# A gated cross-attention layer: another order on all engines up to tile 6, and a last tile in column halves

## The chip, the cores and the metric

The kernel runs on one core of a Trainium2 chip. The core has five engines with instruction streams of their own: TensorE (PE: matmuls, with weight loads in a row PEld of their own), VectorE (DVE), ScalarE (ACT), GpSimd (POOL) and SyncE (SP, which here only issues DMAs). Each works through its stream in the order written and waits at semaphores. The metric is the device time of one execution in microseconds: 838.71 us before the change, the median of 3 runs (838.13 to 838.92).

## The reference

A cross-attention to 77 context rows with a tanh gate, and a gated feed-forward network whose weights and inputs are rounded to a blockwise 4-bit grid, each added to `x` (8 x 512 x 512):

```
def fp4_quant_dequant(x):                  # blocks of 16 along the last axis
    scale = max(max|x| / 6, 1e-12)         # per block
    q = GRID[searchsorted(MID, |x / scale|)] * sign(x) * scale
def fp4_linear(x, w):
    return einsum('bsk,nk->bsn', fp4_quant_dequant(x), fp4_quant_dequant(w))

kp = ctx @ Wk.T ;  vp = ctx @ Wv.T + bv ;  qp = layernorm(x) @ Wq.T + bq
att = softmax(qp @ kp.T / sqrt(512)) @ vp @ Wo.T + bo
x = x + tanh(g_xattn) * att
y = layernorm(x)
h = silu(fp4_linear(y, w_gate)) * fp4_linear(y, w_up)      # 1408 wide
out = x + tanh(g_ffn) * fp4_linear(h, w_down)
```

## The kernel before

`x` is 32 tiles of 128 rows, four to a batch. Before the tiles can run, the weights are made ready: the products of Wk with Wq and of Wv with Wo (`key_product`, `vo_product`, `value_product` on PE), and the rounding of w_gate and w_up (eleven pieces of two row blocks, `gu_...`) and of w_down (four pieces, `down_...`). Rounding one piece takes four engines in turn: VectorE finds the maxima of the blocks (`gu_tops`) and makes scales and reciprocals (`gu_scales`), GpSimd divides (`gu_divide`), ScalarE squares (`gu_squares`), VectorE rounds (`gu_round`), GpSimd multiplies the scale back (`gu_times`). The result is kept as two f16 parts, high and low, and is turned either on PE (`gu_turn`, with `gu_subtract` for the low part) or by transposing DMAs from SyncE (`move_gu`, `move_down`), for which ScalarE makes the high part (`gu_high_of`) and GpSimd the low one (`gu_low_of`). One power of two over all of w_gate and w_up is needed before any scale can be folded: VectorE takes the maximum (`gu_top_of`), PE turns it (`top_turn('gu')`), VectorE makes the power (`power_of`), PE spreads it over the partitions (`power_spread`), VectorE takes it (`gu_power`). The same is done for w_down with 'd', and for values and keys later.

A tile t goes through attention (`att_turn`, `att_scores`, `softmax`, `exps`, `att_values`, `values`), then row statistics (ScalarE's and GpSimd's `x_stats`), normalisation (`x_apply`), rounding of its input (`x_scales`, `x_divide`, `x_squares`, `x_round`, GpSimd's `x_times`, ScalarE's cast `x_high`, VectorE's `x_low`) and a transposing DMA (`x_turn`, into x_T). PE's gate and up products `gate_up(t, c, m)` take column chunk c of 512, 512 and 384; ScalarE's `gate_silu` and VectorE's `hidden(t, c)` make h from them. h is rounded in two parts of 1024 and 384 columns (`h_scales`, `h_divide`, `h_squares`, `h_round`, `h_times`, `h_high`, `h_low`), turned (`h_turn`) and multiplied by w_down (`down(t, g)`, 33 matmuls of 512 columns). `finish(t)` adds the result to the row tile and `store(t)` writes it out. `ln1_stats(b)` and GpSimd's `ln1(b)` are the layer norm of a whole batch of four tiles ahead of its attention.

Each matrix product is done in f16 as high x high, high x low and low x high. PSUM has eight banks of 512 f32 columns; `take(bank, ...)` makes PE wait until the last user of a bank is done.

The order of the work is written out by hand, engine by engine: up to tile 6 as a list of calls in each engine's program, from tile 7 on in a loop with the same pattern for each tile. Nothing else sets it. The lists and the end are what changes.

## Time and profile before

| | |
|---|---|
| median of 3 runs | 838.71 us (838.13 to 838.92) |
| the profiled execution | 838.92 us, span 837.1 us |
| PE busy | 820.6 us, 98% of the span |
| VectorE, ScalarE, GpSimd busy | 659.0, 459.2, 391.3 us |
| granted TensorE clock, mean | 0.996 |

The span is from the first to the last instruction; what is left of the execution's own time, 1.8 us, lies around it. Busy times are those of instructions; the idle time of an engine before an instruction stands in brackets behind it, with what ended it. Each engine's timeline merges neighbouring instructions of one line and shape into a row with a count (x16). PE's f32 matmuls are two instructions each.

### The profile page before, as it was taken

What the parts mean: (1) busy time and instruction counts of PE and PEld (TensorE: products, weight loads), DVE (VectorE), ACT (ScalarE), POOL (GpSimd) and SP (SyncE); (2) the same over time, 40 slices, a digit from 0 to 9 for tenths busy, and PEclk for the clock granted to TensorE, in tenths of its full rate; (3) what the DMA queues carried; (4) which work ended last, traced back from release to release, by engine and by line L of the source; (5) the groups of instructions that cost most, each with busy time, mean ns of one, the idle gap of its engine ahead of it and who ended that gap; (6) DMA issues with size and microseconds to landing.
All of it is one profiled execution on the core that took longest, in us unless ns stands there. A gap on an engine that the chain in (4) does not pass through costs nothing.

```text
span 837.1 us, 11550 instructions
## 1 busy us (share of the span) xinstructions
PE 820.6 (98%) x4049; PEld 412.1 (49%) x4049; DVE 659.0 (79%) x966; ACT 459.2 (55%) x924; POOL 391.3 (47%) x335
## 2 busy tenths in 40 slices
PE   9799999999999999999999999999999999999998
PEld 5456555444554445444544444444544454444443
DVE  4797898899899869786888678876887697877653
ACT  2577766456655575546655566448644755444320
POOL 3489798654434334453334433443344344444321
PEclk9899999999999999999999999999999999999999
DMA  9716623654234325521543255323433253222222
GB/s 316 284 36 160 164 62 72 115 105 113 60 61 129 90 52 112 129 61 25 109 124 65 57 109 125 70 61 85 96 74 61 48 114 80 61 58 53 58 60 73
DMA packets 196897, 79.26 MB, mean 95 GB/s; under 512 B 180595, under 2 KB 181989, under 8 KB 196839
## 3 DMA queue, kind: packets, MB, share of 16 engines
q1 hardware_dynamic: 196839, 78.52, 39.8%
q8 instruction: 32, 0.52, 0.2%
q14 instruction: 26, 0.21, 0.1%
HBM read 22.76 MB, written 8.39 MB: 37 GB/s over the span
## 4 chain that ended last, share of the span: by engine, by line
PE 81%; issue 5%; DVE 4%; ACT 4%; SPq 2%; DMA 2%; POOL 1%; POOLq 0%; ACTq 0%; DVEq 0%
PE banks L1893 54%; PE banks L2014 23%; DMA arena<-in_L_ffn_w_up_dram 1%; DVE arena L1399 1%; SPq L456 1%; ACT unread L913 1%; ACT unread L906 1%; DMA xnT<-xn 1%; PE banks L1887 1%; PE banks L1946 1%; PE banks L1974 1%; PE banks L1973 1%; PE banks L1983 1%; DVE arena L1401 1%; DMA arena<-h_parts 0%
## 5 line engine op out<-in xcount | busy, mean ns | idle before, releaser
L1893 PE MATMUL banks<-wgu_hi,x_T 128*128 128x512 f16 (+1 forms) x1536 | 439.4, 361 | 2.7 <-DVE arena L1553 1.7
L1893 PE MATMUL banks<-wgu_lo,x_T 128*128 128x512 f16 (+1 forms) x768 | 277.5, 361 | 0.0
L2014 PE MATMUL banks<-wd,arena 128*128 128x512 f16 x1056 | 233.8, 379 | 0.5 <-DMA arena<-h_parts 0.5
L1893 PEld LDWEIGHTS banks<-wgu_hi,x_T 128*128 128x128 f16 x1536 | 150.3, 98 | 157.3 <-DVE arena L1553 2.2
L2014 PEld LDWEIGHTS banks<-wd,arena 128*128 128x128 f16 x1056 | 102.8, 98 | 122.4 <-issue 1.5
L646 POOL TENSOR_TENSOR arena<-arena,h_r 128x1024 f32<-128x1024 f32 (+1 forms) x60 | 91.8, 1529 | 113.0 <-DVE h_r L1354 113.0
L646 POOL TENSOR_TENSOR arena<-arena,h_s 128x1024 f32<-128x1024 f32 x64 | 89.2, 1395 | 97.4 <-issue 59.9
L1893 PEld LDWEIGHTS banks<-wgu_lo,x_T 128*128 128x128 f16 x768 | 75.1, 98 | 76.9 <-issue 0.7
L1553 DVE SCALAR_TENSOR_TENSOR arena<-arena,scal,banks 128x512 f32<-128x512 f32 (+1 forms) x90 | 62.2, 691 | 54.5 <-PE banks L1893 35.5
L646 POOL TENSOR_TENSOR xwork<-xwork,x_s 128x512 f32<-128x512 f32 x32 | 33.9, 1058 | 147.2 <-DVE xwork L1401 147.2
L1399 DVE SCALAR_TENSOR_TENSOR arena<-arena 128x384 f32<-128x384 bf16 (+1 forms) x67 | 78.1, 1165 | 28.7 <-ACT arena L842 28.6
L1046 ACT ACTIVATE arena<-banks,scal 128x512 f32<-128x512 f32 (+1 forms) x96 | 61.7, 645 | 57.1 <-PE banks L1893 57.0
L842 ACT ACTIVATE arena<-arena 128x384 bf16<-128x384 f32 (+1 forms) x67 | 54.0, 806 | 28.8 <-POOL arena L646 28.6
L1401 DVE SCALAR_TENSOR_TENSOR arena<-arena 128x384 f32<-128x384 bf16 (+1 forms) x67 | 66.8, 997 | 2.3
L1058 ACT CAST h_parts<-arena 128x1024 f16<-128x1024 f32 x64 | 49.2, 771 | 23.6 <-POOL arena L646 16.1
L1573 DVE TENSOR_TENSOR h_parts<-arena,h_parts 128x1024 f16<-128x1024 f32 x64 | 62.2, 975 | 0.0
L646 POOL TENSOR_TENSOR arena<-arena,valo 128x1024 f32<-128x1024 f32 x22 | 48.9, 2251 | 21.9 <-DVE valo L1354 18.0
L1349 DVE TENSOR_REDUCE h_s<-arena 128x64 f32<-128x1024 f32 (+1 forms) x60 | 52.7, 879 | 0.6
L951 ACT ACTIVATE xwork<-ring,shift,rstd 128x512 f32<-128x512 f32 x29 | 23.6, 814 | 51.0 <-POOL shift L692 50.3
L1052 ACT CAST x_parts<-xwork 128x512 f16<-128x512 f32 x32 | 19.7, 617 | 47.4 <-POOL xwork L646 47.4
L842 ACT ACTIVATE xwork<-xwork 128x512 bf16<-128x512 f32 x29 | 18.2, 628 | 50.0 <-DVE xwork L1528 50.0
L1578 DVE SCALAR_TENSOR_TENSOR ring<-banks,scal,ring 128x512 f32<-128x512 f32 x32 | 23.8, 746 | 24.5 <-PE banks L2014 24.5
(196 smaller groups left out, 1018.6 us busy)
## 6 DMA issues: line engine op xcount, KB each, us to landing
ring<-in_x_dram SPq DMA_DIRECT2D x8, 1024.0 KB, 5.4
out_dram<-ring SPq DMA_DIRECT2D x32, 256.0 KB, 2.3
arena<-in_L_ffn_w_down_dram SPq DMA_DIRECT2D x4, 704.0 KB, 4.1
arena<-in_L_ffn_w_gate_dram SPq DMA_DIRECT2D x5, 512.0 KB, 10.2
arena<-in_L_ffn_w_up_dram SPq DMA_DIRECT2D x5, 512.0 KB, 9.9
ring<-in_L_xattn_Wk_dram SPq DMA_DIRECT2D x4, 256.0 KB, 5.9
ring<-in_L_xattn_Wq_dram SPq DMA_DIRECT2D x4, 256.0 KB, 6.8
wd<-in_ctx_dram SPq DMA_DIRECT2D x1, 1024.0 KB
```

The costliest lines, as they stand in the source:

```text
L646: return e.tensor_tensor(blocks(dst), blocks(src), spread(s), ALU.mult)
L842: return e.activation(c, v, ACT.Square, scale=ROOT)
L1046: e.activation(silu[par][:, 0:n], bank[par][:, 0:n], ACT.Silu, scale=p_gu).then_inc(silu_done, 1)
L1058: e.copy(h_parts[:, PARTS[i]], h_q[:, PARTS[i]]).then_inc(h_hi[i], 1)
L1349: e.tensor_reduce(s, blocks(src), axis=AX_X, op=ALU.max, apply_absolute_value=True).then_inc(*step())
L1399: e.scalar_tensor_tensor(between, square, FLOOR, v, ALU.add, ALU.add).then_inc(*step())
L1401: return e.scalar_tensor_tensor(to, square, FLOOR, between, ALU.add, ALU.subtract)
L1553: e.scalar_tensor_tensor(h_of(t)[:, c0:c0 + n], silu[par][:, 0:n], h_fold, bank[2 + par][:, 0:n], ALU.mult, ALU.mult).then_inc(h_made, 1)
L1573: e.tensor_tensor(h_parts[:, lo], h_q[:, PARTS[i]], h_parts[:, PARTS[i]], ALU.subtract).then_inc(h_lo[i], 1)
L1578: e.scalar_tensor_tensor(xt, down_ps(t)[:, :], out_fold, xt, ALU.mult, ALU.add).then_inc(x2_made, 1)
L1893: ended = e.matmul(at, l, r, start=(i == 0), stop=(i == len(terms) - 1))
L2014: ended = e.matmul(by_k(down_ps(t)[:, :], KD), l, r, start=(k == 0 and i == 0), stop=(k == KH - 1 and i == 2))
```

## The change

Two things. First, in all five programs the calls up to tile 6 stand in another order; no call of them is added or left out. Second, the last tile ends differently: the four transposing DMAs of its h parts wait each for its own signal (the high part's, then the low part's), its down product is done as 66 matmuls of 256 columns into two banks, first all of the left columns, then all of the right, and `finish` and `store` follow for each half.

The list of each engine is long; of each a few lines of the difference:

```diff
 # PE
-            top_turn('gu', top_gu)
             key_product(1)
             key_product(2)
+            top_turn('gu', top_gu)
...
             value_product(3)
+            power_spread('d', pow_d)
+            gu_subtract(7)
             value_product(4)
-            power_spread('d', pow_d)
 # POOL
             x_stats(1)
+            gu_low_of(10)
+            ln1(1)
             x_times(0)
-            gu_low_of(10)
...
             x_times(1)
-            ln1(1)
+            x_stats(3)
             down_times(0)
 # ACT
             gu_squares(10)
...
+            ln1_stats(1)
             prob_copy(0)
-            ln1_stats(1)
 # DVE
+            scale_bo()
             gu_top_of()
-            scale_bo()
...
+            x_low(0)
+            down_scales(3)
+            power_of('d', pow_d)
+            values(0, 3)
 # SP
             x_turn(0)
+            x_turn(1)
             move_values(1)
...
+            store(0)
             h_turn(2)
```

The end:

```diff
+        LAST_BANKS = (4, 5)
 # SP, h_turn(NT - 1)
                     for i, turned in ((0, h_turned), (1, last_turned)):
-                        w.wait_ge(h_lo[i], t + 1)
-                        for p in range(2):
+                        for p, made in ((0, h_hi), (1, h_lo)):
+                            w.wait_ge(made[i], t + 1)
                             cols = slice(p * HID + PARTS[i].start, p * HID + PARTS[i].stop)
                             e.dma_start_transpose(h_T[t % 2][:, cols.start // P:cols.stop // P, :], h_parts[:, cols]).then_inc(turned, 16)
...
-            store(NT - 1)
+            for half in range(2):
+                cols = slice(half * D // 2, (half + 1) * D // 2)
+                w.wait_ge(x2_made, NT + half)
+                e.dma_start(out_rows[NBATCH - 1][:, TILES - 1, cols], x_tile(NT - 1)[:, cols]).then_inc(x_out[(NBATCH - 1) % SLOTS], 16)
 # DVE
+            def finish_half(half):
+                cols = slice(half * D // 2, (half + 1) * D // 2)
+                xt = x_tile(NT - 1)[:, cols]
+                w.wait_ge(down_mm, NT + half)
+                e.scalar_tensor_tensor(xt, bank[LAST_BANKS[half]][:, 0:D // 2], out_fold, xt, ALU.mult, ALU.add).then_inc(x2_made, 1)
 # PE
+            def down_last():
+                t = NT - 1
+                hi, lo = hT[t % 2]
+                w.wait_ge(h_turned, 16 * (NT + 1))
+                for half in range(2):
+                    take(LAST_BANKS[half], (x2_made, NT + half))
+                    rows = slice(half * KD // 2, (half + 1) * KD // 2)
+                    for k in range(KH):
+                        if half == 0 and k * P == SPLIT:
+                            w.wait_ge(last_turned, 32)
+                        for i, (l, r) in enumerate([(hi[:, k, :], wd_hi[:, rows, k, :]), (hi[:, k, :], wd_lo[:, rows, k, :]), (lo[:, k, :], wd_hi[:, rows, k, :])]):
+                            ended = e.matmul(by_k(bank[LAST_BANKS[half]][:, 0:D // 2], KD // 2), l, r, start=(k == 0 and i == 0), stop=(k == KH - 1 and i == 2))
+                    ended.then_inc(down_mm, 1)
```

What this does to the instructions, at the three places that matter most. PE near the start, before: L1922 is `top_turn('gu')`, the 308-column matmuls are key products (those from bqk_col the last of a half), the transposes from ring are `wo_turn`, L1929 is `power_spread('gu')`.

```order
L2146 MATMUL banks<-ident,prob_bytes 128x1 x4
L1922 MATMUL banks<-ident,scal 1x128
L1893 MATMUL banks<-wd,ring 128x308 x8
L1887 MATMUL banks<-ident,ring 128x128 x12
L1929 MATMUL banks<-scal,ones 128x1
```

And in the changed kernel (its lines are numbered some 9 to 22 higher):

```order
L2168 MATMUL banks<-ident,prob_bytes 128x1 x4
L1902 MATMUL banks<-wd,ring 128x308 x8
L1931 MATMUL banks<-ident,scal 1x128
L1896 MATMUL banks<-ident,ring 128x128 x16
L1938 MATMUL banks<-scal,ones 128x1
```

Two key products moved ahead of the turn of the maximum, and the fourth `wo_turn` ahead of the spread.

GpSimd ahead of the down weights, before: var2, rstd2 and shift2 are `x_stats`, var1, rstd1 and shift1 are `ln1`, the 128x1024 subtraction from arena alone is `gu_low_of`, the one into xwork `x_times`, those with h_parts `down_divide` and `down_times`.

```order
L688 TENSOR_SCALAR var2<-var2 128x1
L690 TENSOR_TENSOR rstd2<-var2,neg_half 128x1
L692 TENSOR_TENSOR shift2<-neg_mean2,rstd2 128x1
L646 TENSOR_TENSOR xwork<-xwork,x_s 128x512
L662 TENSOR_TENSOR arena<-arena 128x1024
```

And in the changed kernel:

```order
L690 TENSOR_SCALAR var2<-var2 128x1
L692 TENSOR_TENSOR rstd2<-var2,neg_half 128x1
L694 TENSOR_TENSOR shift2<-neg_mean2,rstd2 128x1
L664 TENSOR_TENSOR arena<-arena 128x1024
L682 TENSOR_SCALAR var1<-var1 128x4
L684 TENSOR_TENSOR rstd1<-var1,neg_half 128x4
L686 TENSOR_TENSOR shift1<-neg_mean1,rstd1 128x4
L648 TENSOR_TENSOR xwork<-xwork,x_s 128x512
```

`gu_low_of(10)` and the three instructions of `ln1(1)` moved ahead of `x_times(0)`.

PE ahead of the first gate product, before: the 512-column matmuls from wd alone are value products 1 to 4 (the last has 104 rows), L1912 is `gu_subtract(7)`, L1922 `top_turn('d')`, L1929 `power_spread('d')`, those from wgu_hi are `gate_up(0, 0, 0)`.

```order
L1893 MATMUL banks<-wd 128x512 x4
L1912 MATMUL banks<-wgu_hi,neg_ident 128x512
L1893 MATMUL banks<-wd 128x512 x4
L1922 MATMUL banks<-ident,scal 1x128
L1893 MATMUL banks<-wd 128x512 x4
L1893 MATMUL banks<-wd 104x512 x4
L1929 MATMUL banks<-scal,ones 128x1
L1893 MATMUL banks<-wgu_hi,x_T0 128x512
```

And in the changed kernel:

```order
L1902 MATMUL banks<-wd 128x512 x8
L1931 MATMUL banks<-ident,scal 1x128
L1902 MATMUL banks<-wd 128x512 x4
L1938 MATMUL banks<-scal,ones 128x1
L1921 MATMUL banks<-wgu_hi,neg_ident 128x512
L1902 MATMUL banks<-wd 104x512 x4
L1902 MATMUL banks<-wgu_hi,x_T0 128x512
```

`power_spread('d')` moved ahead of the last value product, and `gu_subtract(7)` behind the spread.

## Rows read from the trace of the kernel before

**Rows 1.** The page: busy time, clock in 40 slices, weight loads of the down products

```profile
PE 820.6 (98%) x4049; PEld 412.1 (49%) x4049; DVE 659.0 (79%) x966; ACT 459.2 (55%) x924; POOL 391.3 (47%) x335
...
PEclk9899999999999999999999999999999999999999
...
L2014 PEld LDWEIGHTS banks<-wd,arena 128*128 128x128 f16 x1056 | 102.8, 98 | 122.4 <-issue 1.5
```

**Rows 2.** Waits of PE: who for whom, us in total, times, longest

```profile
PE banks L1922 <- DVE scal L1369: 4.9, 1, 4.9
...
PE banks L1893 <- DVE arena L1553: 1.7, 1, 1.7
...
PE banks L1893 <- DVE ring L1553: 1.0, 1, 1.0
```

**Rows 3.** Timeline of PE: start us, us, instruction [idle before <-releaser]

```profile
34.28 0.37 PE L1922 MATMUL banks<-ident,scal 128*1 128x128 f32 x1 [4.88 <-DVE scal L1369]
...
43.56 2.24 PE L1893 MATMUL banks<-wd,ring 128*128 128x308 f32 x8
```

**Rows 4.** Windows: stretch, its length, busy us of each engine, granted clock

```profile
34.30:39.10 4.80, 4.80 (x11) 3.22 (x12) 2.66 (x10) 1.74 (x6) 3.43 (x5) 0.50 0.30 115
```

**Rows 5.** Timeline of DVE to 104 us

```profile
34.14 0.49 DVE L1651 TENSOR_SCALAR h_parts<-h_parts,scal 128x512 f32<-128x512 f32 x1
...
43.18 0.16 DVE L1381 TENSOR_SCALAR scal<-banks 128x1 f32<-128x1 f32 x1 [6.05 <-PE banks L1929]
...
103.19 0.63 DVE L1536 TENSOR_TENSOR x_parts<-xwork,x_parts 128x512 f16<-128x512 f32 x1
```

**Rows 6.** Timeline of POOL, 44 to 102 us

```profile
44.73 19.28 POOL L646 TENSOR_TENSOR arena<-arena,valo 128x1024 f32<-128x1024 f32 x8 [3.86 <-ACT valo L854]
...
89.04 0.19 POOL L688 TENSOR_SCALAR var<-var 128x1 f32<-128x1 f32 x1 [2.37 <-ACT unread L928]
...
98.91 1.06 POOL L646 TENSOR_TENSOR xwork<-xwork,x_s 128x512 f32<-128x512 f32 x1
...
99.92 2.13 POOL L662 TENSOR_TENSOR arena<-arena 128x1024 f16<-128x1024 f32 x1
```

**Rows 7.** Timeline of PE, 102 to 150 us

```profile
102.23 7.03 PE L1893 MATMUL banks<-wd 128*128 128x512 f32 x16
...
109.51 0.39 PE L1893 MATMUL banks<-wgu_hi,x_T 128*128 128x512 f16 x1
...
138.78 0.39 PE L1893 MATMUL banks<-wgu_hi,x_T 128*128 128x512 f16 x1 [1.74 <-DVE arena L1553]
...
149.47 0.39 PE L1893 MATMUL banks<-wgu_hi,x_T 128*128 128x512 f16 x1 [1.00 <-DVE ring L1553]
```

**Rows 8.** Windows around the two ln1 on POOL

```profile
35.50:37.10 1.60, 1.60 (x5) 1.07 (x4) 1.50 (x6) 0.24 (x1) 1.43 (x4) 0.50 0.22 83
...
113.20:117.90 4.70, 4.70 (x23) 2.14 (x22) 4.63 (x4) 3.38 (x5) 4.49 (x3) 1.00 0.00 0
```

**Rows 9.** Timeline of DVE, 135 us to the end

```profile
135.79 2.41 DVE L1536 TENSOR_TENSOR x_parts<-xwork,x_parts 128x512 f16<-128x512 f32 x1 [2.37 <-ACT x_parts L1052]
...
811.92 0.61 DVE L1553 SCALAR_TENSOR_TENSOR arena<-arena,scal,banks 128x384 f32<-128x384 f32 x1 [0.66 <-PE banks L1893]
...
833.85 0.75 DVE L1578 SCALAR_TENSOR_TENSOR ring<-banks,scal,ring 128x512 f32<-128x512 f32 x1 [7.00 <-PE banks L2014]
```

**Rows 10.** Timeline of POOL, 130 to 136 us

```profile
130.50 1.31 POOL L688 TENSOR_SCALAR var<-var 128x1 f32<-128x1 f32 x1 [0.22 <-ACT unread L928]
...
134.05 1.06 POOL L646 TENSOR_TENSOR xwork<-xwork,x_s 128x512 f32<-128x512 f32 x1
```

**Rows 11.** Timeline of PE at the end

```profile
826.53 7.28 PE L2014 MATMUL banks<-wd,arena 128*128 128x512 f16 x33 [0.47 <-DMA arena<-h_parts]
```

**Rows 12.** Timeline of SyncE's queue at the end

```profile
821.79 5.22 SPq L539 DMA_TRANSPOSE arena<-h_parts  x4
```

**Rows 13.** Windows, 180 to 200 us

```profile
180.00:200.00 20.00, 20.00 (x94) 9.05 (x93) 19.33 (x30) 8.11 (x17) 10.76 (x10) 1.00 0.58 154
```

More of the change, by code:

```diff
@@ L1736, in vector_program @@
             hidden(0, 2)
+            hidden(1, 0)
             x_scales(3)
             softmax(1)
-            hidden(1, 0)
             down_round(3)
             hidden(1, 1)
-            hidden(1, 2)
             h_scales(0, 1)
             x_divide(3)
+            sums(1)
             x_round(3)
-            sums(1)
+            values(1, 0)
+            values(1, 1)
+            hidden(1, 2)
+            h_round(0, 0)
+            x_low(3)
             hidden(2, 0)
-            values(1, 0)
-            x_low(3)
             hidden(2, 1)
-            h_round(0, 0)
             h_round(0, 1)
@@ L1754, in vector_program @@
             h_low(0, 0)
-            hidden(2, 2)
-            values(1, 1)
+            values(1, 2)
             h_scales(1, 1)
             h_low(0, 1)
-            values(1, 2)
+            hidden(2, 2)
             h_round(1, 0)
@@ L1768, in vector_program @@
             h_scales(2, 0)
-            x_low(4)
             h_scales(2, 1)
             hidden(3, 1)
+            x_low(4)
+            finish(0)
             h_round(2, 0)
@@ L1774, in vector_program @@
             h_scales(3, 0)
-            values(1, 3)
-            hidden(3, 2)
-            h_scales(3, 1)
-            x_scales(5)
-            h_low(2, 0)
-            x_divide(5)
-            h_low(2, 1)
-            finish(0)
-            finish(1)
-            x_round(5)
-            hidden(4, 0)
-            h_round(3, 0)
-            hidden(4, 1)
-            x_low(5)
-            h_scales(4, 0)
-            h_round(3, 1)
-            value_tops()
-            hidden(4, 2)
+            hidden(3, 2)
@@ L1793, in vector_program @@
+            hidden(4, 0)
+            x_scales(5)
+            x_divide(5)
+            h_low(2, 0)
+            h_low(2, 1)
+            h_scales(3, 1)
+            x_round(5)
+            h_round(3, 0)
+            x_low(5)
+            finish(1)
+            hidden(4, 1)
+            hidden(4, 2)
+            h_round(3, 1)
+            h_scales(4, 0)
+            h_scales(4, 1)
+            value_tops()
+            values(1, 3)
             h_low(3, 0)
-            h_scales(4, 1)
             h_low(3, 1)
-            h_round(4, 0)
@@ L1797, in vector_program @@
-            hidden(5, 0)
             x_scales(6)
             x_divide(6)
+            h_round(4, 0)
+            x_round(6)
+            key_tops()
+            finish(2)
+            hidden(5, 0)
             h_round(4, 1)
-            finish(2)
-            h_low(4, 0)
-            power_of('v', pow_v, KEYS)
-            x_round(6)
             hidden(5, 1)
-            key_tops()
-            x_low(6)
             h_scales(5, 0)
             hidden(5, 2)
-            softmax(2)
-            h_scales(5, 1)
@@ L1812, in vector_program @@
-            x_scales(7)
-            h_round(5, 0)
+            power_of('v', pow_v, KEYS)
+            x_scales(7)
+            x_low(6)
+            x_divide(7)
+            h_low(4, 0)
+            h_round(5, 0)
+            h_low(4, 1)
+            h_scales(5, 1)
+            value_power()
+            softmax(2)
+            h_round(5, 1)
+            value_low(2)
+            finish(3)
+            sums(2)
+            h_low(5, 0)
             power_of('k', pow_k)
-            value_power()
@@ L1816, in vector_program @@
[L1816 to L1818 removed]
+            hidden(6, 0)
             prob_low(2)
[L1820 to L1821 removed]
             x_round(7)
+            hidden(6, 1)
             key_power()
[L1824 to L1826 removed]
             h_scales(6, 0)
+            x_low(7)
             hidden(6, 2)
+            h_scales(6, 1)
             values(2, 0)
[L1830 to L1831 removed]
@@ L2246, in tensor_program @@
             down(1, 1)
-            down(1, 2)
             gate_up(4, 0, 0)
@@ L2252, in tensor_program @@
             gate_up(4, 2, 0)
+            down(1, 2)
             gate_up(4, 2, 1)
@@ L2306, in tensor_program @@
             down(NT - 2, 2)
-            for g in range(NG):
-                down(NT - 1, g)
+            down_last()
 _INS = ["x", "ctx_1024", "g_xattn", "g_ffn", "L0_xattn_Wk", "L0_xattn_Wv", "L0_xattn_bv", "L0_xattn_Wq", "L0_xattn_bq",
```

346 lines of the change are left out of this document (162 added, 184 removed).

## The prediction

> **What bounds the kernel now.** I read the page's busy line first: TensorE (PE) is busy 820.6 of 837.1 us, no other engine over 659 [rows 1]. So the time falls only where PE has a hole, where its matmuls run slowly, or at either end of the program. The list of PE's waits came next: the reader is to see one large hole (4.9 us) and two small ones behind it, of 1.7 and 1.0 us, both for VectorE [rows 2]; the others are shorter, or lie at the very start and in tiles that are not touched. Third came PE's timeline and the granted clock around the large hole. PE stands still for 4.88 us until 34.28 [rows 3], and the clock is at 0.50, the 1.2 GHz level, right behind it: from 34.3 to 39.1 PE is busy 4.80 of 4.80 us, yet does in it what 2.4 us would do at the 2.4 GHz level [rows 4]. All this is the profiled execution: 838.92 us, of which 837.1 are the span and 1.8 lie around it; the median of the runs is 838.71, 0.2 less.
>
> **The change, part by part.**
>
> *A, the start.* PE stands still because top_turn('gu'), which needs VectorE's maximum over all gate and up weights, is ahead of key_product(1) and (2), which need nothing new. The new order swaps them. A key product takes 2.24 us at full clock [rows 3], so PE works from 29.4 to 33.9. The maximum comes later, since scale_bo (0.49 us) is now ahead of it on VectorE [rows 5]: about 34.7 instead of 34.2. The hole shrinks from 4.88 to some 0.8 us, 4.1 gained. I take it that so short a hole leaves the clock up: of the page's forty slices the second alone, which holds the large hole, shows an 8 for the clock, and the slice of the 1.7 us wait shows none [rows 1]. That gives 2.4 more, so PE could be 6.5 us early. VectorE waits 6.05 us until 43.18 for the power that PE spreads [rows 5]; that spread is no longer behind two slow key products, so VectorE starts about 5 us sooner. GpSimd gains less: its wait of 3.86 us before 44.73 [rows 6] goes, less the 0.4 by which one key copy now delays the row statistics on ScalarE, so 3.4.
>
> *B, the first gate product.* PE reaches gate_up(0) at 109.51 [rows 7]. Will it be there 6.5 us sooner? In the new order power_spread('d') and value_product(4) are the last things ahead of it, and the spread needs power_of('d') on VectorE, which now stands behind x_low(0). x_low(0) needs ScalarE's cast of what x_times(0) makes on GpSimd, and that ended at 99.97 before [rows 6]. Two things move it. Earlier: GpSimd's wait until 89.04 is for statistics on the first row tile [rows 6], which hang on PE and ScalarE; between nothing and the 6.5 us of A I estimate 4.3, less than A since ScalarE now does the statistics of the second batch ahead of prob_copy(0). Later: gu_low_of(10), 2.13 us [rows 6], and ln1(1) are now ahead of x_times(0). ln1's three instructions took 1.43 us the first time and 4.49 the second [rows 8]; in the second stretch VectorE was busy 4.63 of 4.70 us with the two-input rounding of the down weights. Where ln1(1) now stands, VectorE has x_round(0), under 2 us of such work, and single-input reductions, so I go by the nearer, quiet row and allow 2.3. Sum: 99.97 - 4.3 + 2.1 + 2.3 = 100.1. From there it is five short instructions of ScalarE and VectorE (the cast, x_low, a down_scales, power_of, values(0,3)), 0.6 to 0.8 us each, going by the 0.63 of x_low(0) [rows 5], 3.6 with the hops between them, and value_product(4), half of 7.03 [rows 7]: gate_up(0) at 107.2. Gain 2.3 of the possible 6.5; bounds 5.4 (all of A, ln1 at 1.43) and -4.2 (nothing of A, ln1 at 4.49).
>
> The Trainium skill (SBUF — State Buffer, Who interferes with whom) says that a VectorE instruction with two SBUF inputs and a GpSimd instruction that reads SBUF exclude each other for a whole instruction. Rows 8 agree: 4.49 against 1.43 us. By that rule, if such VectorE work meets ln1(1) in its new place, x_times(0) would end at 102.3 and the gain of B would be 0.1.
>
> *C, the waits of 1.74 us at 138.78 and of 1.00 at 149.47 [rows 7].* Both are for VectorE's hidden(). The first came late since VectorE waited 2.37 us, until 135.79, for ScalarE's x_high(2) [rows 9], which waited for x_times(2), and that began only at 134.05, behind x_stats(3) from 130.50 on GpSimd [rows 10]. The new order has x_stats(3) ahead of down_times(0), so x_times(2) can begin about 3.5 us sooner; that covers the 1.74, and what VectorE does behind it comes sooner by its 2.37, which covers the 1.00. VectorE hangs on x_low(0) as PE does, so both start from the same shift. Both waits go: 2.7.
>
> The other swaps of A to C I count at nothing: they reorder work of the same amount on engines with idle time, under PE's matmuls. On SyncE x_turn(1) goes ahead of the moves of values and store(0) ahead of h_turn(2); finish(0) is earlier on VectorE too, so nothing waits longer behind it.
>
> *D, the end.* PE waits 0.47 us for the last h transposes [rows 11]. Four of them take 5.22 us of SyncE, 1.3 each [rows 12]. Now each high part goes as soon as ScalarE has made it, while VectorE makes the low one, so the second is issued about one of these 1.3 us sooner, and the 0.47 goes. It can't be more: PE does the down product of the tile before until then. The last 33 matmuls of 512 columns, 7.28 us [rows 11], become 66 of 256: the same columns. If all 33 further weight loads showed, at 98 ns [rows 1] they would cost 3.2; they run beside matmuls of 110 ns, so I take 0. What is left behind PE: the last VectorE instruction shrinks from 512 columns (0.75) to 256; with 0.61 for 384 [rows 9], 0.47: 0.28 gained. The store of the first half lies under the second half's matmuls; the last store, which moves half the bytes, I take as long as before. Sum 0.75; bounds 1.3 and -2.4.
>
> **The sum:** 838.92 - 2.3 - 2.7 - 0.75 = 833.2; less the 0.2 to the median, 833.0.
>
> **The rivals.**
> *All holes go.* x_times(0) is early enough not to hold PE: 4.1 + 2.4 + 2.7 + 0.75 = 10 us, 828.8. For it: PE's work up to tile 3 is the same. Against it: ScalarE and GpSimd have orders of their own, and B's chain runs through both.
> *Given back.* PE comes early to every tile, and the transposed inputs don't: VectorE is busy 19.33 of 20 us from 180 to 200 [rows 13] and has little room to be early. Then A to C end as longer waits in tiles 0 to 5, and D alone is left: 838.0. Against it: between 43 and 136 VectorE waits itself, as at 135.79.
> *Slower.* ln1(1) meets VectorE's rounding in its new place, and the early statistics don't come: x_times(0) ends at 99.97 + 2.13 + 4.49 = 106.6, gate_up(0) is at 113.7, 4.2 late, and PE stands still for longer than in the 4.88 us hole, behind which the clock fell at a cost of 2.4. 6.6 - 2.7 - 0.75 gives 3.2 more: 841.9. It decides once x_times(0) ends after about 105. For it: the wait is in order on GpSimd, with all of its down work behind it. Against it: A's hole is certain to be filled, since both key products have their inputs. That VectorE work and GpSimd exclude each other is the rule of the Trainium skill (SBUF — State Buffer, Who interferes with whom) cited above.
>
> **How the numbers follow.** Forecast 0.58 (its own range 830.5 to 835.5), all holes 0.14, given back 0.17, slower 0.11. About 0.2%, 1.7 us, is what a measurement of this kernel tells from no change, so 837.0 to 840.4 is "the same". Faster: the first two and a part of the third, 0.76; the same 0.14; slower 0.10. The range 828.2 to 837.8 reaches to the first rival and into the second, and leaves out the third.
>
> **What would show it.** A: no wait of PE over 1.5 us before 40, the granted clock at 1.00 from 20 on, and VectorE's gu_power at about 38. B: x_times(0) ends at about 100 and gate_up(0) starts at about 107, PE having waited for power_of('d'). C: no wait of PE for hidden() between 110 and 160. D: no gap ahead of the last down products, 66 matmuls in 7.3 us, a last VectorE instruction under 0.5 us. Wrong would be: a second fall of the clock, a wait of several us ahead of gate_up(0), or new waits for x_T or h_T in tiles 1 to 5.

## The result, and the profile after

The change makes the kernel 0.2% faster: 836.51 us against 838.06 (medians of 14 runs each), ratio 0.9978, 95% interval 0.9969 to 0.9986. A second comparison gave 836.12 against 838.52, ratio 0.997 (0.996 to 0.998). So 1.6 to 2.4 us were gained, where 5.7 had been forecast; 836.5 lies in the stated range, but well under half of the forecast gain came. (The ratios are not those of the medians, so figures from the two differ by some tenths of a microsecond.)

The first profiled execution of the changed kernel was of a rare, longer kind (850.21 us; the other 13 took 835.7 to 837.3), so the rows below are of another one, of 835.83 us with a span of 834.0 (run after_again). In the changed kernel VectorE's, ScalarE's and GpSimd's line numbers are 2 higher than in [rows 1 to 13], PE's 9 or more (L1893 is now L1902). The page's busy line and clock, which answer to [rows 1]:

```profile
PE 822.2 (99%) x4082; PEld 413.5 (50%) x4082; DVE 661.7 (79%) x967; ACT 458.7 (55%) x924; POOL 396.0 (47%) x335
...
PEclk9999999999999999999999999999999999999999
```

The half-clock slice is gone. PE's timeline, at the places that the forecast named:

```profile
35.97 1.14 PE L1896 MATMUL banks<-ident,ring 128*128 128x128 f32 x8 [0.86 <-ACT valo L1118]
...
37.34 2.34 PE L1902 MATMUL banks<-wd,ring 128*128 128x308 f32 x8
...
81.22 1.13 PE L1992 MATMUL banks<-ring,prob_bytes 77*128 77x512 f32 x2 [0.85 <-ACT prob_bytes L986]
...
106.97 0.38 PE L1902 MATMUL banks<-wgu_hi,x_T 128*128 128x512 f16 x1
107.18 0.38 PE L1902 MATMUL banks<-wgu_lo,x_T 128*128 128x512 f16 x1
...
120.72 1.27 PE L1896 MATMUL banks<-ident,xn 128*128 128x128 f32 x8 [1.28 <-ACT xn L943]
...
203.88 5.34 PE L2021 MATMUL banks<-wd,arena 128*128 128x512 f16 x24 [0.42 <-DMA arena<-h_parts]
...
261.90 0.38 PE L1902 MATMUL banks<-wgu_hi,x_T 128*128 128x512 f16 x1
...
823.92 7.38 PE L2037 MATMUL banks<-wd,arena 128*128 128x256 f16 x66 [0.21 <-DMA arena<-h_parts]
```

The 4.88 us hole [rows 3] has become one of 0.86 us and two under 0.2, and key_product(3) starts at 37.34 instead of 43.56. The two waits for hidden() [rows 7] are gone. The 0.86 us are for wo_copy(0), no longer for the maximum. New are 0.85 us for prob_copy(0), 1.28 us for ln1_apply(1) and 0.42 for the h transposes. Set against before, where gate_up of tile 7 begins at

```profile
264.27 0.38 PE L1893 MATMUL banks<-wgu_hi,x_T 128*128 128x512 f16 x1
```

the span falls into four stretches:

| stretch | before | changed | forecast | measured |
|---|---|---|---|---|
| to gate_up(0) (A, B) | 109.51 | 106.97 | -2.3 | -2.54 |
| gate_up(0) to gate_up(7) (C) | 154.76 | 154.93 | -2.7 | +0.17 |
| gate_up(7) to the last down (D) | 562.26 | 562.02 | -0.47 | -0.24 |
| last down to the end of the span (D) | 10.58 | 10.12 | -0.28 | -0.46 |
| sum | | | -5.75 | -3.07 |

The two executions differ by 838.92 - 835.83 = 3.09. That the medians differ by less has a likely reason: of 25 executions of before, 13 had a mean granted clock of 0.996 and took 838.5 to 840.3, 12 had 0.998 and took 837.5 to 838.3. The profile that the forecast started from is of the first kind; by the mean clock, a part of its 2.4 us of half clock is not there in the second, though none of the second was profiled.

### The profile page after: what moved, and what is told of

It is laid out like the page before. It is cut to its first block, busy times and chain, and to the rows that moved or that the text cites. A ratio compares the mean times of both kernels' runs of the same rounds, so it can differ in the third digit from the quotient of the medians.

```text
span 848.4 us, 11615 instructions
## 1 busy us (share of the span) xinstructions
PE 826.1 (97%) x4082; PEld 415.8 (49%) x4082; DVE 672.4 (79%) x967; ACT 458.9 (54%) x924; POOL 390.7 (46%) x335
## 4 chain that ended last, share of the span: by engine, by line
PE 73%; DVE 11%; issue 5%; ACT 4%; SPq 3%; DMA 3%; POOL 2%; DVEq 0%; POOLq 0%; ACTq 0%
PE banks L1902 47%; PE banks L2021 21%; DVE banks L1401 2%; DVE arena L1403 2%; DMA ring<-in_L_xattn_Wo_dram 1%; ACT unread L908 1%; ACT unread L915 1%; SPq L455 1%; PE banks L1992 1%; PE banks L2037 1%; POOL arena L648 1%; DVE arena L1401 1%; DMA xnT<-xn 1%; PE banks L1955 1%; PE banks L1983 1%
## 5 line engine op out<-in xcount | busy, mean ns | idle before, releaser
L1902 PE MATMUL banks<-wgu_hi,x_T 128*128 128x512 f16 (+1 forms) x1536 | 440.0, 361 | 0.3 <-DVE arena L1555 0.3
L1902 PE MATMUL banks<-wgu_lo,x_T 128*128 128x512 f16 (+1 forms) x768 | 277.5, 361 | 0.0
L2021 PE MATMUL banks<-wd,arena 128*128 128x512 f16 x1023 | 227.0, 379 | 0.5 <-DMA arena<-h_parts 0.5
L1902 PEld LDWEIGHTS banks<-wgu_hi,x_T 128*128 128x128 f16 x1536 | 150.4, 98 | 154.5 <-issue 1.0
L2021 PEld LDWEIGHTS banks<-wd,arena 128*128 128x128 f16 x1023 | 99.6, 98 | 117.8 <-issue 0.9
L1902 PEld LDWEIGHTS banks<-wgu_lo,x_T 128*128 128x128 f16 x768 | 75.1, 98 | 77.5 <-issue 1.3
L648 POOL TENSOR_TENSOR xwork<-xwork,x_s 128x512 f32<-128x512 f32 x32 | 37.1, 1161 | 151.5 <-DVE xwork L1403 151.5
L844 ACT ACTIVATE arena<-arena 128x384 bf16<-128x384 f32 (+1 forms) x67 | 54.0, 806 | 28.1 <-POOL arena L648 27.9
L844 ACT ACTIVATE xwork<-xwork 128x512 bf16<-128x512 f32 x29 | 18.2, 629 | 50.1 <-DVE xwork L1530 50.1
```

Source lines behind the costliest of these rows:

```text
L648: return e.tensor_tensor(blocks(dst), blocks(src), spread(s), ALU.mult)
L844: return e.activation(c, v, ACT.Square, scale=ROOT)
L1902: ended = e.matmul(at, l, r, start=(i == 0), stop=(i == len(terms) - 1))
L2021: ended = e.matmul(by_k(down_ps(t)[:, :], KD), l, r, start=(k == 0 and i == 0), stop=(k == KH - 1 and i == 2))
```

## The experiments

**The tail alone, the orders alone, the first swap alone.** Four kernels ran beside each other: the changed one again, before with the last tile's change only, the changed orders with the last tile as before, and before with this:

```diff
 # PE
-            top_turn('gu', top_gu)
             key_product(1)
             key_product(2)
+            top_turn('gu', top_gu)
 # ScalarE
-            ln1_stats(0)
             key_copy(0)
+            ln1_stats(0)
```

> The changed kernel unaltered, timed again beside before and profiled again. In the first profile PE waits 3.80 us until 86.82 for prob_copy(0), the granted clock is 0.50 from 86.5 to 93.3, PE waits 5.97 us until 116.98 for power_of('d'), and the clock is 0.50 again from 113.8 to 120.6; that execution took 850.21 us, the others of the same kernel 835.7 to 837.3. Theory 'first product': the same two holes stand in the usual executions too, only shorter, so that no clock falls; 836.5 us, ratio 0.9978, gate_up(0) at about 109, as late as before (109.51), so that all of the start's gain is gone by then. Rival 'later tiles': gate_up(0) starts at about 105 to 107 and the gain is lost behind it, in new waits for x_T or h_T.

> The kernel before with the last tile's change alone, all orders as before. By the prediction's D: 0.75 us faster, ratio 0.9991, hole before the last down product (0.47 us) gone, span end 10.3 us behind the last down product's first matmul (10.58 before). By the first profile of the changed kernel, where the hole is still 0.54 and the end comes 10.12 us behind that first matmul: 0.4 us faster, ratio 0.9995. Rival: the halved matmuls or the second store cost more than they give, 0 to 1 us slower, ratio 1.000 to 1.001.

> The changed kernel with the last tile as before: the five orders alone. Theory 'first product': nearly all of the measured gain is here, 1.2 to 1.5 us, ratio 0.9982 to 0.9986, with the holes at about 83 to 87 (prob_copy(0)) and ahead of power_spread('d'). Rival 'the end carries it': under 0.5 us faster, ratio 0.9994 to 1.000, the gain being the last tile's.

> The kernel before with one swap: top_turn('gu') moved behind key_product(1) and (2) on PE, and key_copy(0) ahead of ln1_stats(0) on ScalarE, which the swap needs. By the prediction's A the 4.88 us hole shrinks to about 1 and the clock stays at 1.00, so PE is 4 to 6.5 us early by 44. Theory 'first product': without the other swaps ScalarE's and GpSimd's orders up to gate_up(0) are those of before, so more of this reaches gate_up(0) than in the changed kernel: 2 to 4 us faster, ratio 0.995 to 0.9976. Rival 'VectorE is the limit': VectorE's rounding of the gate and up weights paces everything up to tile 0, a start that is early on PE turns into later waits, and the time is within 1 us of before, ratio 0.999 to 1.001. A further possibility is a clock that falls anyway: 2.4 us less of gain.

Measured: 0.997 (0.996 to 0.998) for the changed kernel, 0.9986 (0.9977 to 0.9995) for the tail, 0.9988 (0.9979 to 0.9997) for the orders, 0.9956 (0.9944 to 0.9969) for the one swap. By these ratios the tail gains about 1.2 us (0.6 by the medians) and the orders about 1.0; neither theory's figure for the orders was met exactly, as the tail carries half. The two expectations on where the changed kernel loses time were both half wrong: gate_up(0) is early (106.97, within the rival's 105 to 107), the 0.85 us wait for prob_copy(0) does stand in the usual executions, that for power_of('d') does not, and what is lost behind gate_up(0) goes neither to x_T nor mostly to h_T but to ln1_apply(1).

The main finding is that one swap out of the whole list gains 3.9 us, more than all of them together. PE in that kernel:

```profile
104.70 0.39 PE L1893 MATMUL banks<-wgu_hi,x_T 128*128 128x512 f16 x1
...
133.99 0.39 PE L1893 MATMUL banks<-wgu_hi,x_T 128*128 128x512 f16 x1 [1.74 <-DVE arena L1553]
...
144.67 0.39 PE L1893 MATMUL banks<-wgu_hi,x_T 128*128 128x512 f16 x1 [1.00 <-DVE ring L1553]
```

gate_up(0) comes at 104.70, 4.81 earlier than before, and everything behind it is moved by the same 4.8: both waits for hidden() stand as they were (1.74 and 1.00). So mechanism A gives 4.8 us at the first gate product (between two profiled executions). VectorE's rounding, the rival, does not take it. The other early swaps give 2.27 of it back (106.97).

**One swap and the tail; then C by itself.** swap_tail is before with the swap above and the tail. swap_tail_times2 adds the prediction's C and nothing else:

```diff
 # GpSimd
-            x_stats(3)
             x_times(2)
+            x_stats(3)
 # ScalarE
-            x_apply(3)
             x_high(2)
+            x_apply(3)
```

> The kernel before with the one swap of the start (top_turn('gu') behind two key products, key_copy(0) ahead of ln1_stats(0)) and the last tile's change, nothing else. If the two add: 0.9956 x 0.9986 = 0.9942 of before, 4.9 us faster, gate_up(0) at 104.7 as with the swap alone and the rest of the program shifted by the same 4.8 up to the tail. Rival: a part of the tail's gain belongs to the later start of the last tile and is lost, ratio 0.9950 to 0.9956.

> As swap_tail, and x_times(2) on GpSimd ahead of x_stats(3), x_high(2) on ScalarE ahead of x_apply(3): the prediction's mechanism C by itself. With the swap alone GpSimd's x_stats(3) takes from 125.70 to 129.25, then x_times(2) runs, and PE waits 1.74 us until 133.99 for hidden(0, 2) and 1.00 us until 144.67 for hidden(1, 0). By the prediction x_times(2) starts 3.5 us sooner and both waits go: 2.7 us faster than swap_tail, or 3.2 with the time that a wait costs beside its bracket. Rival: the second wait hangs on down_round(3) (4.04 us on VectorE, behind GpSimd's down_times) and stays: 1.7 to 2.0 us. Second rival: x_stats(3) late makes tile 3's input late, a new wait of 1 to 2 us ahead of gate_up(3): 0 to 0.7 us.

Measured: 834.06 us, 0.995 (0.9938 to 0.9963), and 831.96 us, 0.9925 (0.9913 to 0.9938). The first interval holds both the sum of the parts (0.9942) and the rival's 0.9950 to 0.9956, so it does not tell them apart. In the profiled execution of swap_tail gate_up(0) comes at 106.08 instead of the expected 104.7: PE waits 1.57 us for wo_copy(0), and behind that the granted clock is at 0.50 for 3.4 us; the other four executions have a mean clock of 1.000. The second kernel is 2.1 us faster than the first. GpSimd and PE in it:

```profile
126.95 2.44 POOL L648 TENSOR_TENSOR xwork<-xwork,x_s 128x512 f32<-128x512 f32 x1
129.47 1.45 POOL L690 TENSOR_SCALAR var<-var 128x1 f32<-128x1 f32 x1
```

```profile
140.54 0.39 PE L1902 MATMUL banks<-wgu_hi,x_T 128*128 128x512 f16 x1 [0.32 <-ACT arena L1048]
```

x_times(2) now runs ahead of x_stats(3), which takes the three instructions from 129.47 on. The waits of 1.74 and 1.00 us are gone; in their place PE waits 0.32 for a gate_silu and, at 143.52, 0.22 for the exponentials of a softmax (ScalarE's exps). C's mechanism is right, and worth about 2 us of the expected 2.7 where it is done without the other swaps.

**The late orders alone.** If C is right, why is it not in the changed kernel? late_alone is swap_tail up to the first gate product and has the changed orders from there on.

> swap_tail up to the first gate product (PE's calls ahead of gate_up(0), ScalarE's ahead of gate_silu(0, 0), VectorE's ahead of down_round(0), GpSimd's and SyncE's to the same place), and from there on the changed kernel's orders, with down_divide(3) and x_stats(3) on GpSimd ahead of down_times(0). Theory 'new waits cancel C': the two waits for hidden() go (2.7 us), but new ones for ln1_apply(1), h_T and xn come, so the time is that of swap_tail within 0.5 us, ratio 0.9945 to 0.9955. Rival 'C is lost only because the changed kernel is late at its first gate product': behind swap_tail's own start the late orders bring their 2 to 2.7 us, ratio 0.992 to 0.9926, as in swap_tail_times2.

Measured: 834.57 us, 0.9955 (0.9942 to 0.9968): swap_tail's time, as the theory of new waits said; the rival's 0.992 to 0.9926 is outside. Both waits for hidden() that C aimed at are gone there. In their place stand one of 0.28 us for hidden() at 225.59, 0.58 for the h transposes at 202.18, and this one:

```profile
118.86 1.27 PE L1896 MATMUL banks<-ident,xn 128*128 128x128 f32 x8 [1.89 <-ACT xn L943]
```

Together 2.75 us, against the 2.74 that went: the late orders are worth nothing net even behind an early start. In the changed kernel the wait is the 1.28 at 120.72. ScalarE ahead of it (L844 is down_squares(2), L943 ln1_apply(1)):

```profile
118.51 1.36 ACT L844 ACTIVATE arena<-arena 128x1408 bf16<-128x1408 f32 x1
119.77 2.92 ACT L943 ACTIVATE xn<-ring,shift,rstd 128x512 f32<-128x512 f32 x4
```

x_stats(3), from 116.80 on, and down_squares(2) now stand ahead of ln1_apply(1), and PE's att_turn(1, 0) needs its first quarter.

**Putting ln1_apply(1) first.** Two attempts on the changed kernel: after_ln1 moves ln1_apply(1) ahead of the two; after_ln1b moves two xn_copy with it:

```diff
 # ScalarE, after_ln1b
-            x_stats(3)
-            down_squares(2)
             ln1_apply(1)
             xn_copy(1, 0)
-            down_high_of(0)
             xn_copy(1, 1)
+            x_stats(3)
+            down_squares(2)
+            down_high_of(0)
```

> The changed kernel with ln1_apply(1) on ScalarE ahead of x_stats(3) and down_squares(2), which stand ahead of it there. In the changed kernel PE waits 1.28 us until 120.72 for the xn that ln1_apply(1) makes (119.77 to 122.69), behind x_stats(3) and down_squares(2) (116.80 to 119.87). Theory 'new waits cancel C': with that wait gone 1.3 to 1.8 us faster than the changed kernel, ratio to before about 0.9951 to 0.9956. Rival 'later tiles have the limit anyway': PE runs into hidden() or x_T soon behind, 0 to 0.5 us, ratio 0.9964 to 0.997.

> The changed kernel with ln1_apply(1), xn_copy(1, 0) and xn_copy(1, 1) on ScalarE ahead of x_stats(3) and down_squares(2). In after_ln1 the 1.28 us wait for ln1_apply(1) went, but PE then waited 2.21 us until 127.53 for an xn_copy that stood behind x_stats(3) and down_squares(2), and the clock fell behind that. Theory 'ScalarE is overbooked there': x_stats(3) has to be early for C and delays what PE needs; set behind the copies it comes 3 to 5 us later, GpSimd's x_stats(3), down_times(0) and x_times(2) wait for it, and PE's wait moves on to hidden(0, 2) or to x_T(3): 0 to 1 us faster than the changed kernel, or slower if the clock falls (up to 3 us). Rival 'the wait was only put in a bad place': 1.3 to 1.8 us faster than the changed kernel, ratio 0.995 to 0.9955.

Measured: 838.46 us, 1.0004 (0.9995 to 1.0012), and 841.06 us, 1.0025 (1.0013 to 1.0038): 2.3 and 4.9 us above the changed kernel's 836.12, worse than any expectation. The wait for ln1_apply(1) goes in both, and PE stands a little later, for the copies of xn behind the same ScalarE work; first after_ln1, then after_ln1b:

```profile
127.53 3.08 PE L1902 MATMUL banks<-keyq,xnT 128*128 128x77 f32 x16 [2.21 <-ACT xnT L975]
```

```profile
137.19 1.99 PE L1902 MATMUL banks<-keyq,xnT 128*128 128x77 f32 x8 [2.36 <-ACT xnT L975]
```

What the copies stand behind is seen in ScalarE's rows of after_ln1 (L896 is down_high_of(0), L975 the xn_copy that PE waits for):

```profile
125.63 1.36 ACT L896 CAST arena<-arena 128x1408 f16<-128x1408 f32 x1 [2.02 <-POOL arena L648]
126.90 0.58 ACT L975 COPY xnT<-banks 128x512 f32<-128x512 f32 x1
```

ScalarE waits 2.02 us there for GpSimd's down_times(0), and that stands behind GpSimd's x_stats(3), which needs ScalarE's: put later on ScalarE, x_stats(3) comes back to PE through GpSimd. So it was not that ScalarE had too much to do, as the theory had it; the wait moves on because the engines hang on each other in a ring. In both profiles the granted clock is at 0.50 for some 6.8 us around these waits (128.2 to 135.1 and 136.3 to 143.1). The profiled execution of after_ln1 is its longest (840.48 us), but even the two of its eleven whose mean clock was 1.000 took 837.6 and 837.9, more than any of the nine of the changed kernel beside before (835.7 to 836.6); so the clock is not all of it.

**The wait for prob_copy(0).** In the changed kernel ln1_stats(1) stands ahead of prob_copy(0) on ScalarE. after_prob puts prob_copy(0) first, after_prob2 prob_copy(0) and key_copy(5).

> The changed kernel with ln1_stats(1) on ScalarE behind prob_copy(0). In the changed kernel PE waits 0.85 us until 81.22 for prob_copy(0), which stands behind ln1_stats(1) (74.96 to 80.60 on ScalarE). Theory: that wait goes, gate_up(0) comes at 105.9 instead of 106.97 and the program is 0.9 to 1.1 us faster than the changed kernel, ratio to before about 0.9957 to 0.996. Rival: ln1_stats(1) then delays x_stats(0) and with it x_times(0), and gate_up(0) waits for power_of('d'): no gain, ratio 0.997.

> The changed kernel with prob_copy(0) and key_copy(5) on ScalarE ahead of ln1_stats(1). In after_prob, where key_copy(5) stayed behind ln1_stats(1), PE's wait moved to that copy (3.70 us until 85.31), VectorE came to down_scales and x_low(0) while GpSimd divided (2.25, 2.38 and 2.58 us for instructions of 0.14, 0.69 and 0.20), and PE waited 5.98 us for power_of('d'). Theory 'statistics late, then the cliff': PE's 0.85 us wait goes, but ln1_stats(1) holds ScalarE until about 85 and x_stats(0) is 1.7 us late; x_times(0) ends at 101 or later, VectorE again meets the divides, and the time is 3 to 11 us above the changed kernel, ratio 1.000 to 1.010. Rival 'key_copy(5) was all of it': 0.9 to 1.1 us faster than the changed kernel, ratio 0.9957 to 0.996.

Measured: 847.24 us, 1.0113 (1.0098 to 1.0128), and 838.6 us, 1.0013 (0.9992 to 1.0034): 11.1 and 2.5 us above the changed kernel. In after_prob I had left key_copy(5) behind the statistics, and PE waited for it, as it waited for key_copy(6) in after_prob2. First after_prob, then after_prob2:

```profile
85.31 3.38 PE L1902 MATMUL banks<-wd,ring 128*128 128x308 f32 x8 [3.70 <-ACT keyq L1114]
...
113.01 0.58 PE L1938 MATMUL banks<-scal,ones 1*128 1x1 f32 x2 [5.98 <-DVE scal L1379]
```

```profile
89.99 4.47 PE L1902 MATMUL banks<-wd,ring 128*128 128x308 f32 x8 [3.05 <-ACT keyq L1114]
```

In both the clock falls at the first of these waits (0.50 from 86.5 to 89.9, and from 89.1 to 95.9), in after_prob once more at the second (from about 110.3 to 117.1). The 5.98 us at 113.01 come from VectorE, which was busy with these instructions while GpSimd ran three divides, 8.12 us from 103.55 on:

```profile
103.94 2.25 DVE L1354 TENSOR_SCALAR h_parts<-h_parts 128x88 f32<-128x88 f32 x1
...
106.85 2.38 DVE L1538 TENSOR_TENSOR x_parts<-xwork,x_parts 128x512 f16<-128x512 f32 x1
109.15 2.58 DVE L1354 TENSOR_SCALAR h_parts<-h_parts 128x88 f32<-128x88 f32 x1
```

```profile
101.37 1.06 POOL L648 TENSOR_TENSOR xwork<-xwork,x_s 128x512 f32<-128x512 f32 x1
...
103.55 8.12 POOL L648 TENSOR_TENSOR arena<-arena,h_parts 128x1408 f32<-128x1408 f32 x3
```

The same instructions in the changed kernel, where they end as the divides begin (100.76, below):

```profile
98.20 0.14 DVE L1354 TENSOR_SCALAR h_parts<-h_parts 128x88 f32<-128x88 f32 x1
...
100.06 0.69 DVE L1538 TENSOR_TENSOR x_parts<-xwork,x_parts 128x512 f16<-128x512 f32 x1 [0.99 <-ACT x_parts L1054]
100.67 0.20 DVE L1354 TENSOR_SCALAR h_parts<-h_parts 128x88 f32<-128x88 f32 x1
```

The three take 6.2 us longer. The Trainium skill (SBUF — State Buffer, Who interferes with whom) states that a VectorE instruction with two SBUF inputs contends with a GpSimd instruction that reads SBUF, that a tensor_scalar can contend with GpSimd too, by a mode that takes both ports, and that the one which comes second is held up for the whole instruction of the other. These rows agree for both kinds of instruction; which mode the tensor_scalar ran in they don't show. The reciprocals between them, with one input each, took 0.70 us in both kernels. after_prob2 had x_low(0) at 0.69 us again: the expected meeting with the divides did not come, and its cost is the wait for key_copy(6) and the clock.

**Which engine's early orders cost the 2.27 us.** Three kernels took back the early orders of two engines at a time in the changed kernel.

> The changed kernel with PE's and ScalarE's calls ahead of the first gate product in the order of swap_alone (PE's calls ahead of gate_up(0), ScalarE's ahead of gate_silu(0, 0)); all else as changed. The two are taken back together since each waits for the other's. Theory 'the 2.3 us are lost on PE, in its waits for ScalarE': gate_up(0) starts at 104.5 to 105.3 instead of 106.97, and the time is 1.7 to 2.5 us under the changed kernel, ratio about 0.994 to 0.995. Rival 'VectorE and GpSimd set it': gate_up(0) stays at 106.5 to 107.5 and the ratio at 0.997. Third possibility: the mixed orders wait for each other, several us slower.

> The changed kernel with VectorE's and GpSimd's calls up to the same place in the order of before (VectorE's ahead of down_round(0), GpSimd's ahead of the work on tile 2; down_divide(3) and x_stats(3) stay ahead of down_times(0)). Theory 'lost on PE, in its waits for ScalarE': gate_up(0) stays at 106.5 to 107.5, ratio 0.9965 to 0.9975. Rival 'VectorE and GpSimd set it': gate_up(0) comes at 104.5 to 105.3, ratio 0.994 to 0.995.

> As ea_pe_act was meant: the changed kernel with PE's and ScalarE's calls ahead of the first gate product in the order of swap_alone. In ea_pe_act PE's list was by mistake that of before, with top_turn('gu') ahead of key_product(1) and (2), so that the wait of 4.63 us and the half clock stood in it and nothing follows for the question. Theory 'the 2.3 us are lost on PE, in its waits for ScalarE': gate_up(0) starts at 104.5 to 105.5 instead of 106.97, ratio about 0.994 to 0.9955. Rival 'VectorE and GpSimd set it': gate_up(0) at 106.5 to 107.5, ratio 0.997. Third: PE's order of before asks for vo_product(3), prob_turn(0) and the d maximum at places where VectorE's new order has them later; in ea_pe_act PE waited 1.24, 1.73, 1.88 and 1.52 us there (at 61.82, 83.20, 108.15 and 113.38). If they stay, gate_up(0) is at 109 to 112, ratio 1.000 to 1.005, and the orders of the engines can only be changed together.

Measured: 847.12 us (1.0099, 1.0086 to 1.0112), 842.68 us (1.0054, 1.0041 to 1.0068) and 841.95 us (1.0051, 1.0037 to 1.0065). gate_up(0) comes at 117.3, 114.3 and 111.8. ea_pe_act lacked the swap on PE and says nothing. In the others the mixed orders wait for each other; PE in ea_pe_act2:

```profile
77.69 0.63 PE L1970 MATMUL banks<-ident,prob 128*77 128x128 f32 x4 [1.27 <-ACT prob L980]
...
102.63 0.27 PE L1931 MATMUL banks<-ident,scal 128*1 128x128 f32 x1 [1.87 <-DVE scal L1418]
...
107.86 3.68 PE L1902 MATMUL banks<-wd 128*104 128x512 f32 x8 [1.52 <-DVE ring L1516]
```

The third possibility held: the early orders of the engines belong together, and the question can't be answered by taking back two of them. It stays open which of the swaps costs most. What the windows show is where it goes. Stretch, length, busy us of PE; the changed kernel and the one with the swap alone up to gate_up(0):

```profile
25.00:107.00 82.00, 78.67 (x291) 43.51 (x290) 71.12 (x88) 57.27 (x122) 71.88 (x44) 1.00 0.53 147
```

```profile
25.00:104.70 79.70, 76.16 (x290) 43.96 (x288) 69.20 (x89) 59.66 (x126) 70.72 (x42) 1.00 0.55 156
```

PE's idle time is the same (3.3 and 3.5 us), but its busy time is 78.67 against 76.16 us for the same instructions at the same clock.

**Two steps further.** best puts wo_copy(0) and (1) on ScalarE ahead of key_copy(1) and (2) in swap_tail_times2; best2 also puts att_turn(0, 1) on PE between two gu_turn and the gu_subtract that wait for ScalarE's casts.

> swap_tail_times2 with wo_copy(0) and (1) on ScalarE ahead of key_copy(1) and (2). In swap_tail_times2 PE waits 1.77 us until 37.27 for wo_copy(0), and the granted clock is 0.50 for 3.4 us from 37.6 on, which costs 1.7; with the swap alone the same wait was 0.94 and the clock stayed. Theory: the wait shrinks by the 0.7 of the two key copies to about 1.0, the clock stays at 1.00: 0.7 to 2.4 us faster, 829.6 to 831.3, ratio 0.9900 to 0.9920. Rival: the key products behind it then wait for key_copy(1): no gain, ratio 0.9925.

> best, with att_turn(0, 1) on PE between gu_turn(2), gu_turn(3) and the two gu_subtract that wait for ScalarE's casts of them. In the kernels with the old order there PE waits 0.24 and 0.10 us by the brackets (52.37 and 52.85 in swap_tail). Theory 'a short wait costs more than its bracket': the time from gu_turn(2) to vo_product(1) shrinks by 0.5 to 0.7 us, since two waits go. Rival: by the 0.34 of the brackets. Either is below what the medians can tell; it is read from the two traces.

Measured: 832.11 us, 0.992 (0.9908 to 0.9932), and 832.13 us, 0.9922 (0.991 to 0.9933): no difference from swap_tail_times2. The fall of the clock that best was to remove stood, by the mean clocks, in one of five executions of swap_tail_times2 only, so the medians had little to gain. In best the wait for wo_copy(0) shrinks to 1.25 us, but PE runs into a longer one, for GpSimd's first gu_times:

```profile
36.64 0.66 PE L1896 MATMUL banks<-ident,ring 128*128 128x128 f32 x4 [1.25 <-ACT valo L1118]
...
44.59 1.06 PE L1908 MATMUL banks<-ident,arena 128*128 128x128 f32 x8 [1.81 <-POOL arena L648]
...
50.20 1.04 PE L1908 MATMUL banks<-ident,arena 128*128 128x128 f32 x8
51.48 0.88 PE L1921 MATMUL banks<-wgu_hi,neg_ident 128*128 128x512 f16 x2 [0.24 <-ACT wgu_hi L860]
...
52.63 0.59 PE L1902 MATMUL banks<-valo,ring 128*128 128x512 f32 x1
```

```profile
50.01 1.04 PE L1908 MATMUL banks<-ident,arena 128*128 128x128 f32 x8
...
51.31 0.84 PE L1921 MATMUL banks<-wgu_hi,neg_ident 128*128 128x512 f16 x2
52.00 1.02 PE L1902 MATMUL banks<-valo,ring 128*128 128x512 f32 x2
```

From gu_turn(2) to vo_product(1) best takes 52.63 - 50.20 = 2.43 us and best2 52.00 - 50.01 = 1.99: 0.44 less. The brackets that went are 0.24 and about 0.10, and 0.08 is left; the gain is 0.18 more than that, between the two theories.

The fastest kernel is thus swap_tail_times2, with best and best2 beside it: some 6 us under before and 4 under the changed kernel, with four calls moved and the new tail, instead of five reordered lists.

## Why the prediction was wrong, point by point

*A, the start: right in the main.* The hole shrank from 4.88 to 0.86 us, the clock stayed at 1.00, PE was 6.2 us early at key_product(3) (6.5 forecast), and VectorE took the power at 37.45 (38 forecast):

```profile
37.45 0.16 DVE L1383 TENSOR_SCALAR scal<-banks 128x1 f32<-128x1 f32 x1 [2.13 <-PE banks L1938]
```

The hole that is left is another one than forecast: the maximum came at 33.5 instead of 34.7 and held nothing up, and PE waits for wo_copy(0). By itself the swap is worth 3.9 us in medians and 4.8 at gate_up(0). Of the term, the 2.4 for the clock was taken from an execution with a mean clock of 0.996, and only half of them have that.

*B, the first gate product: the number was met, but by luck; the mechanism was wrong.* x_times(0) ended at 99.4 (100.1 forecast), behind ln1(1), which took 1.6 us there (from the first to the end of the second row), near the quiet 1.43 of [rows 8] and not the 2.3 allowed:

```profile
96.77 0.19 POOL L682 TENSOR_SCALAR var<-var 128x4 f32<-128x4 f32 x1
...
98.14 0.24 POOL L686 TENSOR_TENSOR shift<-neg_mean,rstd 128x4 f32<-128x4 f32 x1
98.32 1.06 POOL L648 TENSOR_TENSOR xwork<-xwork,x_s 128x512 f32<-128x512 f32 x1
...
100.76 10.23 POOL L648 TENSOR_TENSOR arena<-arena,h_parts 128x1408 f32<-128x1408 f32 x4
```

gate_up(0) came at 106.97 (107.2). But PE did not wait for power_of('d') there, as B said it would. VectorE had the power ready at 102.09, and PE came to spread it at 103.00:

```profile
101.95 0.14 DVE L1379 TENSOR_SCALAR scal<-scal 1x1 int32<-1x1 int32 x1
```

```profile
103.00 0.38 PE L1938 MATMUL banks<-scal,ones 1*128 1x1 f32 x2
```

So the chain over GpSimd left PE 0.9 us of room, not much, but it did not hold PE. PE was late by itself, with 2.5 us more busy time on the way than with the swap alone (above), where gate_up(0) is at 104.70. Most of what I had weighed as the price of unavoidable order was the price of the other swaps.

*C, the two waits: this is the step that failed.* "Both waits go: 2.7" was right of the waits, and swap_tail_times2 shows it to be worth 2 us. The sentence behind it, "the other swaps of A to C I count at nothing: they reorder work of the same amount on engines with idle time", was wrong. On ScalarE the change puts x_stats(3) and down_squares(2) ahead of ln1_apply(1), and there ScalarE's rows show no idle time from 113.71 to 125.98: the new wait of 1.28 us at 120.72 is for it. With 0.42 at 203.88 for the h transposes, 0.18 at 211.99 for xn and 0.27 at 227.44 for hidden() it makes 2.15 us by the brackets, and PE's busy time from gate_up(0) to gate_up(7) grows too (first the changed kernel, then before):

```profile
107.00:261.90 154.90, 152.75 (x789) 78.88 (x787) 139.41 (x201) 95.06 (x178) 91.25 (x66) 1.00 0.40 87
```

```profile
109.50:264.30 154.80, 152.07 (x789) 79.13 (x789) 140.19 (x201) 94.24 (x177) 90.14 (x70) 1.00 0.39 82
```

That is 152.75 against 152.07 us for the same 789 matmuls. Together 2.8: all of C. late_alone shows the same from another start. So this term, put at nothing, was worth as much as C's gain; before gate_up(0) the other swaps cost 2.27 us more.

*D, the end: right in size.* Forecast 0.75; 0.70 between the two profiles, and for the tail alone 1.2 by the ratio (0.4 to 1.9 by its interval) and 0.6 by the medians. Its parts were mis-sized against each other: the last hole does not go but only shrinks (0.47 to 0.21, and to 0.24 in tail_alone), while the end behind the last down product gains 0.46 instead of 0.28, since the last VectorE instruction takes 0.48 instead of 0.75 and the time from its end to the end of the span falls from 837.1 - 834.60 = 2.5 [rows 9] to 834.0 - 831.82 = 2.2 us. The 66 matmuls took 7.38 us against 7.28 [rows 11].

```profile
831.34 0.48 DVE L1586 SCALAR_TENSOR_TENSOR ring<-banks,scal,ring 128x256 f32<-128x256 f32 x1 [3.12 <-PE banks L2037]
```

*The rivals.* "Given back" was nearest in size (838.0), but not by its mechanism: PE was not held by x_T or h_T in tiles 0 to 5 for want of room on VectorE, but mostly by ScalarE's order. "Slower" had the right kind of place. Its point of decision, x_times(0) after about 105, was too late: in after_prob it ended at 102.4 and gate_up(0) came at 119.0, through VectorE and GpSimd meeting at the down scales and x_low(0) instead of at ln1(1). The execution of 850.21 us shows the same: x_times(0) ended at 106.4 (the rival's figure was 106.6), although ln1(1) took only 1.9 us; the three VectorE instructions took 2.25, 2.37 and 2.58 us; and PE waited for power_of('d'), as B had it:

```profile
116.98 0.58 PE L1938 MATMUL banks<-scal,ones 1*128 1x1 f32 x2 [5.97 <-DVE scal L1379]
```

What made that execution late, from a wait of 3.80 us for prob_copy(0) on, is not shown.

## What to carry to other kernels

Before a move on an engine is priced at nothing, name the instructions that it pushes back and the engine that waits for each: busy shares over the whole span (ScalarE 55%) do not show that an engine is full, or waits in its order for another, in the 10 us that matter. Where a change is a long list of swaps, price them as separate changes: here one swap gained 3.9 us, a second pair 2, the tail about 1, and the rest lost what lay between that and the result. An instruction that is only put later, as x_stats(3) was on ScalarE, comes back through the engine that needs it; the edit that held left it where it was on ScalarE and let x_times(2) go ahead of it on GpSimd.

## What the runs showed of the hardware

A wait cost PE more here than its bracket. In the rows a matmul's record is 0.38 us long while the next starts 0.21 later (106.97 and 107.18 in the changed kernel), so records overlap by about 0.17, and so much of a wait is hidden in busy time. Many short waits therefore show as a longer busy time: the 78.67 against 76.16 us above. That this explains the whole 2.5 us is an inference: in another order other shapes of matmul also stand next to each other, and no run separates the two. Only best2's 0.18 beside its brackets has a run of its own, and it is one execution against one.

The length of a wait alone does not tell whether the clock falls behind it. It stayed at 1.00 behind waits of 1.81 us (best, 44.59) and 1.89 us (late_alone, 118.86), and fell to 0.50 for 3.4 us behind one of 1.57 us in the profiled execution of swap_tail, which had another of 0.37 us shortly ahead of it. One program can differ in this from execution to execution: four of swap_tail's five had a mean clock of 1.000, this one 0.998.

A small VectorE instruction took more than ten times as long beside GpSimd: the TENSOR_SCALAR of 128 x 88 elements in after_prob, 2.25 and 2.58 us against 0.14 and 0.20, shown above. So a chain of short instructions that was 3 us late, by the end of x_times(0), lost 6.2 us more.
